# Graph attention on one core: mask transposes moved from TensorE to the DMA queue, VectorE's compares taken a quarter ahead

### What is the reference?

```python
x: (4096, 256) f32; adj: (4096, 4096) int32; W: (256, 256); a_l, a_r: (4, 64)
mask = A + eye(n) > 0
Wh = (H @ W).reshape(n, 4, 64)
sl = einsum('nhd,hd->nh', Wh, a_l);  sr = einsum('nhd,hd->nh', Wh, a_r)
e = leaky_relu(sl[:, :, None] + sr.T[None, :, :], 0.2)
e = where(mask[:, None, :], e, -inf)
alpha = softmax(e, axis=2)
out = elu(einsum('nhm,mhd->nhd', alpha, Wh).reshape(n, 256))
result = layernorm(x + out)
```

### What was edited?

- The mask bytes are laid out so that two neighbouring bytes make a 16-bit element, and the DMA queue of SyncE transposes them, two DMAs for each column block, straight into `mask` (every second 16-bit element of a row). TensorE's transposes and VectorE's copy out of PSUM are gone. VectorE's cast now writes 0xA0 or 0 itself, so that no AND is needed. A load of `adj` is two DMAs.
- `pair` is split into `signs` (the negatives) and `positive`. VectorE makes its compares for the next quarter between the two, one quarter ahead. ScalarE may overwrite the compare bytes once `signs` is done.
- TensorE takes the negative masks of a quarter first, after `signs`, and then the positive ones; before, the two alternated.
- In a row block 91 instead of 95 of the 128 compares are ScalarE's; in the last row block 83 instead of 82.

```diff
-    SHARE = ((7, 6, 6, 6), (6, 6, 6, 6), (6, 6, 6, 5), (6, 5, 6, 6))
-    SHARE_LAST = ((6, 6, 5, 5), (5, 5, 6, 5), (5, 5, 4, 5), (5, 5, 5, 5))
+    SHARE = ((6, 6, 6, 5), (6, 6, 6, 5), (6, 6, 6, 5), (6, 5, 6, 5))
+    SHARE_LAST = ((6, 6, 6, 5), (5, 5, 6, 5), (5, 5, 4, 5), (5, 5, 5, 5))
...
-    FLIP, EITHER = 0x80 * BYTES, 0xA0 * BYTES
-    EDGE_CODE = 0.9375
+    FLIP, EITHER = 0x80 * BYTES, 0xA0
...
-                sp.dma_start(adj_in[:, q % 2], src.rearrange("(p s) m -> p s m", s=SUB)).then_inc(adj_loaded[q % 2], 16)
+                rows_of = src.rearrange("(g p r) m -> g p r m", g=2, r=2)
+                for g in range(2):
+                    sp.dma_start(adj_in[:, q % 2, 2 * g:2 * g + 2], rows_of[g]).then_inc(adj_loaded[q % 2], 16)
+
+            def turn_mask(c, q):
+
+                sp.wait_ge(bytes_ready, NB * c + (q + 1))
+                sp.sem_inc(mask_free, 1)
+                by = adj_by[:, q % 2, :].bitcast(U16).rearrange("p (g m) -> p g m", g=2)
+                to = mask[:, c & 1, q, :].bitcast(U16).rearrange("p (b g n) -> p b g n", b=SUB, g=2)
+                for g in range(2):
+                    sp.dma_start_transpose(to[:, :, g, :], by[:, g, :]).then_inc(mask_landed[q % 2], 16)
...
                 load_adj(*divmod(q + 2, NB))
+                turn_mask(0, q)
...
             load_res(0)
+            sp.wait_ge(wh_done, NB)
+            sp.sem_inc(mask_free, 1)
 
             def during(c, more):
 
                 first = isinstance(c, int) and c == 0
                 last = isinstance(c, int) and c == NB - 1
+                if not last and not first:
+                    sp.wait_ge(signs_ready, NQ * H * c)
+                    sp.sem_inc(mask_free, 1)
                 if not last:
                     load_adj(c + 1, 2)
+                    turn_mask(c + 1, 0)
                     load_adj(c + 1, 3)
+                    turn_mask(c + 1, 1)
...
+                    turn_mask(c + 1, 2)
...
+                if not last:
+                    turn_mask(c + 1, 6)
+                if more:
                     load_adj(c + 2, 1)
+                if not last:
+                    turn_mask(c + 1, 7)
...
-            def turn_mask(c, q):
-
-                pe.wait_ge(bytes_ready, NB * c + (q + 1))
-                start = isinstance(c, int) and c == 0
-                if not start:
-                    pe.wait_ge(mask_ready, NB * c + (q - 1))
-                elif q >= 1:
-                    pe.wait_ge(mask_ready, q)
-                bank = rb[:, 1, :] if start else tb[:, q % 2, :]
-                by = adj_by[:, q % 2, :].bitcast(F32).rearrange("p (s w) -> p s w", s=SUB)
-                for s in range(SUB):
-                    last = nc.tensor.transpose(bank[:, s * P:(s + 1) * P], by[:, s, :], ident[:])
-                last.then_inc(mask_turned, 1)
-
-            def unit(c, h, prep):
+            def unit(c, h):
 
                 u = H * c + h
                 for k in range(NQ):
-                    if prep and k % 2 == 0:
-                        turn_mask(c + 1, (NQ * h + k) // 2)
-                    pe.wait_ge(pair_ready, NQ * u + (k + 1))
+                    pe.wait_ge(signs_ready, NQ * u + (k + 1))
                     if isinstance(c, int) and u == 0:
                         pe.wait_ge(parts_ready, QB * (k + 1))
                     by = [m.bitcast(F8).rearrange("p (q b s j) -> p q b s j", q=QB, b=SUB, s=SUB)
@@ -355,11 +368,14 @@
                         pe.wait_ge(acc_free, u - 1)
                     pe.sem_inc(quarter_begun, 1)
                     begun = set()
-                    for s in range(SUB):
-                        for q in range(QB):
-                            for b in range(SUB):
-                                for i in range(2):
-                                    bank, col = sums(h, s, i)
+                    for i in (1, 0):
+                        if i == 0:
+                            pe.wait_ge(pair_ready, NQ * u + (k + 1))
+                            pe.sem_inc(quarter_begun, 1)
+                        for s in range(SUB):
+                            bank, col = sums(h, s, i)
+                            for q in range(QB):
+                                for b in range(SUB):
...
-                    act.wait_ge(pair_ready, NQ * (h - 1) + k + 1)
+                    act.wait_ge(signs_ready, NQ * (h - 1) + k + 1)
...
-                act.wait_ge(pair_ready, g - (NQ - 1))
+                act.wait_ge(signs_ready, g - (NQ - 1))
...
             def bytes_free(c, q):
 
-                dve.wait_ge(adj_loaded[q % 2], 16 * (4 * c + (q // 2 + 1)))
+                dve.wait_ge(adj_loaded[q % 2], 32 * (4 * c + (q // 2 + 1)))
                 if not isinstance(c, int) or NB * c + q >= 2:
-                    dve.wait_ge(mask_turned, NB * c + (q - 1))
+                    dve.wait_ge(mask_landed[q % 2], 32 * (4 * c + q // 2))
 
             def to_bytes(q):
 
-                nc.vector.tensor_scalar(adj_by[:, q % 2, :].bitcast(F8).rearrange("p (m s) -> p s m", s=SUB), adj_in[:, q % 2], 0.0,
-                                        EDGE_CODE, ALU.is_le, ALU.subtract, saturate=False).then_inc(bytes_ready, 1)
+                nc.vector.tensor_scalar(adj_by[:, q % 2, :].rearrange("p (g m r) -> p g r m", g=2, r=2),
+                                        adj_in[:, q % 2].rearrange("p (g r) m -> p g r m", g=2), 0.0, float(EITHER),
+                                        ALU.is_gt, ALU.mult).then_inc(bytes_ready, 1)
 
             def cast_adj(c, q):
                 bytes_free(c, q)
                 to_bytes(q)
 
-            def take_mask(c, q):
-
-                dve.wait_ge(mask_turned, NB * c + (q + 1))
-                bank = rb[:, 1, :] if isinstance(c, int) and c == 0 else tb[:, q % 2, :]
-                nc.vector.tensor_scalar(mask[:, c & 1, q, :], bank.bitcast(U32), EITHER, None,
-                                        ALU.bitwise_and).then_inc(mask_ready, 1)
-
             def add_own(c):
 
-                dve.wait_ge(mask_ready, NB * c + (c + 1))
+                dve.wait_ge(mask_landed[0], 32 * (4 * c + (c // 2 + 1 if isinstance(c, int) else 4)))
+                dve.wait_ge(mask_landed[1], 32 * (4 * c + ((c + 1) // 2 if isinstance(c, int) else 3)))
                 diagonal = mask[:, c & 1, c, :]
                 nc.vector.tensor_tensor(diagonal, diagonal, own[:].rearrange("p s n -> p (s n)"), ALU.bitwise_or).then_inc(own_added, 1)
                 dve.wait_ge(own_added, c + 1)
                                                    255.0, ALU.is_le, ALU.mult)
                 last.then_inc(cmp_dve, 1)
 
-            def pair(c, h, k):
+            def signs(c, h, k):
 
                 g = NQ * (H * c + h) + k
                 dve.wait_ge(cmp_act, g + 1)
                 dve.wait_ge(cmp_dve, g + 1)
-                dve.wait_ge(mask_ready, NB * c + QB * (k + 1))
+                for landed in mask_landed:
+                    dve.wait_ge(landed, 32 * (4 * c + (k + 1)))
                 if not isinstance(c, int) or g >= NQ:
                     dve.wait_ge(quarter_done, g - (NQ - 1))
                 m = mask[:, c & 1, QB * k:QB * (k + 1), :].rearrange("p q n -> p (q n)")
                 nc.vector.scalar_tensor_tensor(out=pairs[k][1], in0=sgn[:, k, :], scalar=FLIP, in1=m,
                                                op0=ALU.bitwise_xor, op1=ALU.bitwise_and).then_inc(signs_ready, 1)
-                dve.wait_ge(signs_ready, g + 1)
+
+            def positive(c, h, k):
+
+                dve.wait_ge(signs_ready, NQ * (H * c + h) + k + 1)
                 nc.vector.tensor_scalar(pairs[k][0], pairs[k][1], FLIP, 2, ALU.bitwise_and,
                                         ALU.logical_shift_right).then_inc(pair_ready, 1)
+
+            def pair(c, h, k):
+                signs(c, h, k)
+                positive(c, h, k)
...
                     if k % 2 == 0 and prep:
                         bytes_free(c + 1, t)
-                    compare(c, h, k)
+                    if h == 0 and k == 0 and not isinstance(c, int):
+                        add_own(c)
+                    signs(c, h, k)
+                    if (h, k) != (H - 1, NQ - 1):
+                        compare(c, h + (k + 1) // NQ, (k + 1) % NQ)
+                    elif not isinstance(c, int) or c < NB - 1:
+                        compare(c + 1, 0, 0)
+                    positive(c, h, k)
                     whole = sums_of(c, h, k, K_ADD, LATE_ADD)
                     if whole is not None:
                         add_sums(*whole)
                     if k % 2 == 0 and prep:
                         to_bytes(t)
-                    if k % 2 == 1 and t == 0:
-                        take_mask(c, NB - 1)
-                    elif k % 2 == 1 and prep:
-                        take_mask(c + 1, t - 1)
-                    if h == 0 and k == (1 if isinstance(c, int) else 0):
+                    if k == 1 and h == 0 and isinstance(c, int):
                         add_own(c)
```

(24 more changed lines are left out.)

### Where does the old version spend its time?

How to read it: one execution, slowest core, us unless ns; L and a number is a source line. 1 busy time by engine, 2 the same in 40 slices (tenths; PEclk the granted TensorE clock), 3 DMA queues, 4 the chain that set the end, 5 groups by cost and what they waited for, 6 DMA issues and landing times.

```text
span 685.1 us, 21228 instructions
## 1 busy us (share of the span) xinstructions
PE 576.9 (84%) x8675; PEld 561.5 (82%) x8675; DVE 614.0 (90%) x1014; ACT 562.3 (82%) x1016; POOL 80.8 (12%) x60
## 2 busy tenths in 40 slices
PE   3978236899979969996999789996999699997991
PEld 3856136899978969996999789996999699997991
DVE  3587799798897999999999999999999999999984
ACT  1466799677778996999699988998799889989862
POOL 2647587000000000000000000000000000000000
PEclk9988657899999989998999989998999899999996
DMA  7885322343444444544654445444554535101000
GB/s 262 220 287 149 130 61 63 113 143 105 138 136 146 146 139 149 170 140 126 187 160 126 149 133 162 141 134 148 178 162 124 157 115 183 67 11 57 9 2 32
DMA packets 51789, 90.11 MB, mean 132 GB/s; under 512 B 2000, under 2 KB 14800, under 8 KB 51696
## 3 DMA queue, kind: packets, MB, share of 16 engines
q1 hardware_dynamic: 47472, 84.48, 40.2%
q10 hardware_dynamic: 4224, 4.19, 1.7%
HBM read 84.41 MB, written 4.26 MB: 129 GB/s over the span
## 4 chain that ended last, share of the span: by engine, by line
issue 84%; DVE 7%; PE 3%; DMA 3%; POOL 1%; ACT 1%; SPq 0%; POOLq 0%; DVEq 0%
DVE store_parts L777 3%; PE acc L405 2%; DMA adj_in<-in_adj 2%; POOL store_parts L320 1%; DMA bits<-in_x 1%; DVE bits L627 1%; DVE adj_by L586 1%; PE tb L379 1%; DVE wmax L728 1%; DVE mask L709 0%; ACT y L484 0%; DVE mask L597 0%; ACT y L512 0%; SPq L215 0%; PE acc L388 0%
## 5 line engine op out<-in xcount | busy, mean ns | idle before, releaser
L366 PE MATMUL acc<-store_parts,bits 128*128 128x130 f16 x8192 | 502.7, 224 | 40.6 <-issue 25.3
L366 PEld LDWEIGHTS acc<-store_parts,bits 128*128 128x128 fp8e4 x8192 | 495.5, 99 | 45.0 <-issue 44.2
L454 ACT ACTIVATE sgn<-slb,slr 128x512 int8<-128x512 f32 x698 | 443.2, 724 | 10.2 <-DVE bits L630 6.4
L627 DVE SCALAR_TENSOR_TENSOR bits<-sgn,mask 128x1024 uint32<-128x1024 uint32 x128 | 158.1, 1235 | 19.9 <-ACT sgn L454 13.4
L614 DVE TENSOR_SCALAR sgn<-slb,nsr 128x512 uint8<-128x512 f32 x262 | 113.9, 480 | 0.3
L586 DVE TENSOR_SCALAR adj_by<-adj_in 128x2048 fp8e4<-128x2048 int32 x64 | 90.2, 1410 | 6.5 <-DMA adj_in<-in_adj 6.5
L630 DVE TENSOR_SCALAR bits<-bits 128x1024 uint32<-128x1024 uint32 x128 | 91.0, 711 | 4.4
L469 ACT ACTIVATE scratch<-acc,cn 128x130 f32<-128x130 f32 x128 | 46.7, 367 | 38.2 <-PE acc L366 38.2
L304 POOL TENSOR_TENSOR rstd<-var,half 128x4 f32<-128x4 f32 x8 | 9.2, 1156 | 552.5 <-DVE var L683 552.5
L340 PE MATMUL tb<-ident,adj_by 128*128 128x128 f32 x224 | 36.9, 291 | 29.9 <-issue 23.7
L340 PEld LDWEIGHTS tb<-ident,adj_by 128*128 128x128 f32 x224 | 25.5, 150 | 30.9 <-issue 30.9
(11 more groups left out here) (72 smaller groups left out, 202.2 us busy)
## 6 DMA issues: line engine op xcount, KB each, us to landing
adj_in<-in_adj SPq DMA_DIRECT2D x64, 1024.0 KB, 6.1
slb<-sl_rows SPq DMA_DIRECT2D x32, 256.0 KB, 6.4
bits<-in_x SPq DMA_DIRECT2D x8, 512.0 KB, 9.9
xin<-in_x SPq DMA_DIRECT2D x8, 512.0 KB, 3.5
out<-y ACTq DMA_DIRECT2D x8, 512.0 KB, 4.8
wext<-in_L_gnn_W SPq DMA_DIRECT2D x1, 256.0 KB, 2.8
mask<-in_L_gnn_a_l SPq DMA_DIRECT2D x1, 128.0 KB, 4.5
mask<-in_L_gnn_a_r SPq DMA_DIRECT2D x1, 128.0 KB, 6.1
```

The source lines that it names most:

```text
L366: last = nc.tensor.matmul(acc[:, bank, col:col + PW], by[i][:, q, b, s, :], parts[:, QB * k + q, b, h, i, :], start=first, stop=final, ski ...
L454: last = nc.scalar.activation(to[:, q, b, :], slb[:, h, :], ACT.Sign, bias=slr[:, QB * k + q, b, H + h:H + h + 1])
L627: nc.vector.scalar_tensor_tensor(out=pairs[k][1], in0=sgn[:, k, :], scalar=FLIP, in1=m, op0=ALU.bitwise_xor, op1=ALU.bitwise_and).then_inc ...
```

### What were the times without the change?

| what | value |
|---|---|
| time, median of 3 (lowest to highest) | 686.31 us (686.22 to 686.87) |
| the profiled execution: its time, its span | 686.94 us, 685.1 us |
| VectorE (DVE) busy | 614.0 us, 90% |
| TensorE (PE) busy | 576.9 us, 84% |
| ScalarE (ACT) busy | 562.3 us, 82% |
| GpSimd (POOL) busy | 80.8 us, 12% |
| granted TensorE clock, mean | 0.924 |
| DMA moved | 90.11 MB, 132 GB/s over the span |

### What happened to the run time?

Run time went down by 4.6%.

The changed kernel takes 655.09 us (median; 653.8 to 656.35) against 686.59 us of the kernel before beside it. The ratio is 0.954, with a 95% interval of 0.9519 to 0.956: 31.5 us less. The time and the forecast of 654 us agree; the reason that the forecast gave does not, as the experiments show.

What follows compares the result with a forecast made beforehand. VectorE was taken to bound before and after: net 3.6 us less work plus 0.5 us shorter waits, about 4 us a block. Over seven and a half blocks 30 us, plus about 3 from the opening: 654 us, range 637 to 688.

Steps and rivals of the forecast that it cites:

- VectorE is fullest, and keeps bounding: Row blocks: VectorE, busy 71.8 of each 75 us, 68.6 us of a block, bounds before and after the change.
- 5.5 us of reads off: Row block, VectorE: eight PSUM reads of 0.684 us go away, 5.5 us a block.
- 1.9 us of compares on: Row block, VectorE: four more compares of 0.480 us, 1.9 us a block.
- the 3.6 us forecast: Row block, VectorE: reads off less compares on, net 3.6 us less work, leaving 65.0 us.
- TensorE's idle time ahead of the transposes is the wait for VectorE's bytes: Row blocks, TensorE: 23.9 us idle in 4.2 blocks, mostly ahead of mask transposes, is waiting for VectorE's bytes.
- Comparing a quarter ahead shortens waits by 0.5 us: Row block: comparing a quarter ahead and starting TensorE on negative masks, 0.69 us earlier, shortens waits; 0.5 us allowed.
- The opening stage gives about 3 us: Opening stage: the same reads and transposes stand in its chain, so their removal gives about 3 us.
- the forecast had 30: Row blocks: 4 us less a block over seven and a half blocks, 30 us in all.
- The DMA queue takes the transposes; at 4 us each it would be the limit: DMA queue: sixteen 128 KB transposes a block fit; at 4 us each, an eighth takes over 10 us instead of 8.9.
- 1 us was estimated: DMA queue: at the loads' rate, a 128 KB transpose would need about 1 us.
- The slower outcome, with a block of 80 us: Row blocks: strided two-byte transposes at 4 us each make the kernel end near 745 us; chance of slower 0.18.

### Why was the prediction right in its time and wrong in its reason?

**Main cause of the outcome.** The kernel went from 686.6 to 655.1 us (ratio 0.954, 0.9519 to 0.956) because a row block went from 71.8 to 67.6 us. Of the parts of the change, undone one at a time in the changed kernel, two carry time: with VectorE's eight PSUM reads a block put back it took 667.35 us (block 69.7 us), and with ScalarE's share put back from 91 to 95 compares 663.42 us (block 68.6 us). With TensorE's transposes put back the block stayed at 67.6 us (658.09 us in all), and with VectorE's old order as well (652.91 us). So what shows is VectorE's relief, 5.5 us of reads a block, which also paid for four more compares on VectorE and four fewer on ScalarE: 2.1 and 1.0 of the 4.2 us. It shows only together with the rest of the change, since relief of VectorE alone in the kernel before gave 0.3 us a block.

**"VectorE is fullest, and keeps bounding": this step failed.** The forecast took the engine with the largest busy share (71.8 of 75 us) as the limit of the kernel before. With 10 of VectorE's 33 compares a block left out of the kernel before, which took its busy time from 68.9 to 65.1 us a block, it took 680.59 us, ratio 0.9953, and the block 71.5 us: no limit. With TensorE's transposes left out instead, 682.49 us and 71.9 us; with both left out, 675.24 us and 71.0 us. In its place the runs point to a ring of waits over three engines, each of which holds the next:

- At each turn of its loop TensorE stood idle for 5.7 to 6.3 us. With the loop written out, and nothing else changed, that idle time was gone and the kernel took 679.22 us, a block of 70.2 us. The Trainium skill (Runtime: NRT & Kernel Launch, section Instruction fetch mechanics) says that a taken branch to a target outside the fetched window stalls until that code is loaded by DMA. The trace agrees as far as it can, with 5.87 us at one such edge that are gone without the jump; that the time is the loading's, no run shows.
- After that gap TensorE also ran slowly. The granted clock was 0.61 over the 5 us after it, between its two levels (0.50 is 1.2 GHz, 1.00 is 2.4 GHz), and 1.00 after that; the first 128 matmuls took 8.95 us and the next 128 took 7.54 us.
- ScalarE could not scale the sums of a block's first head until TensorE had done its four quarters: it waited 2.65 us for them in the kernel before, and 4.61 us when VectorE's compares were left out, so that this only moved a wait.

In the kernel before, one turn adds up so: TensorE restarts at 396.31 us, ScalarE is released at 414.11 (17.8 us), TensorE ends the block's last quarter at 454.32 + 7.76 = 462.08 (48.0 us, of ScalarE's compares, VectorE's combination and TensorE's last quarter), and restarts at 467.98 (5.9 us of jump): 71.7 us.

```profile
396.31 1.11 PE L340 MATMUL tb<-ident,adj_by 128*128 128x128 f32 x4 [5.87 <-issue]
397.21 8.95 PE L366 MATMUL acc<-store_parts,bits 128*128 128x130 f16 x128
...
406.44 7.54 PE L366 MATMUL acc<-store_parts,bits 128*128 128x130 f16 x128
...
414.11 0.37 ACT L469 ACTIVATE scratch<-acc,cn 128x130 f32<-128x130 f32 x1 [2.65 <-PE acc L366]
...
454.32 7.76 PE L366 MATMUL acc<-store_parts,bits 128*128 128x130 f16 x128
...
467.98 1.11 PE L340 MATMUL tb<-ident,adj_by 128*128 128x128 f32 x4 [5.90 <-issue]
```

The same three pieces, at the same edge, hardly change when work is left out of the kernel before: 18.4 + 47.4 + 5.7 us without the ten compares, 17.4 + 48.0 + 6.2 us without the transposes, and 17.6 + 47.2 + 6.4 us without both. In the second piece TensorE was idle for only some 1 us in the kernel before, but the piece stayed at 48.0 us without the transposes, so TensorE's work did not set it. In the first piece the clock stood against the relief: in all three of these kernels the granted clock was 0.50 over the 5 us after the restart, where it was 0.61 with all the work. That this ring is what set the block is read from the traces and fits the runs; a run that shortens one piece of it by a known amount is only the one without the jump, and of its 5.9 us 1.6 came out of the block.

**Why the sum came out right.** The forecast counted 5.5 us of reads off, 1.9 us of compares on, and 0.5 us for the order: 4.1 us a block, from 71.6 to 67.5. Measured were 71.8 and 67.6. The right number rests on errors that cancel. VectorE's busy time fell by more than the 3.6 us forecast (275.66 us in four blocks before, 253.55 after: from 68.9 to 63.4 us a block, so 5.5 us). Its cast got cheaper, from 1.382 to 1.224 us, 1.3 us a block, which the forecast held equal, and the new order saves 1.4 us of busy time (64.8 us a block with the old one). The reads in turn are 4.5 us of busy time a block, not 5.5, as successive instructions overlap (67.9 us with the reads put back). Against that, VectorE does not bound after the change either: its idle time, which the forecast let fall from 3.0 to 2.5 us a block, rose from 2.9 to 4.2 us. ScalarE is idle 4.6 us. The timeline of the changed kernel shows that these two now hold each other:

```profile
347.24 1.23 DVE L637 SCALAR_TENSOR_TENSOR bits<-sgn,mask 128x1024 uint32<-128x1024 uint32 x1 [1.81 <-ACT sgn L468]
...
387.67 1.06 ACT L492 ACTIVATE y<-y 128x1024 f32<-128x1024 f32 x1 [3.96 <-DVE y L673]
```

VectorE waits 1.81 us for ScalarE's signs in the middle of the block, then runs with little idle time up to its divide at 387.6 us, for which ScalarE's Exp has waited 3.96 us. Then ScalarE runs with 0.68 us of idle time until VectorE waits for it again. ScalarE no longer waits for TensorE's sums (no idle time before them between 275 and 575 us, against 11.1 us before). That fits what single parts cost: with VectorE's eight reads (5.5 us) put back the block grew by 2.1 us, and with four of ScalarE's compares left out, 2.9 us, it shrank by 1.0 us, to 646.99 us in all. A part of each piece of work stands in the ring, and none of them wholly.

**"TensorE's idle time ahead of the transposes is the wait for VectorE's bytes": misread.** Of the 23.9 us in 300 us that the forecast read so, 17.7 have the label "issue" and 6.3 that of a cast which had ended 8 us before. It is the turn of the loop, as said above: with the loop written out it was gone, though the bytes came as before.

**"Comparing a quarter ahead shortens waits by 0.5 us": not seen.** With the old order the changed kernel took 652.91 us, ratio to the kernel before 0.9534 against 0.954.

**"The opening stage gives about 3 us": too much.** The chain of waits reaches the first row block at 117.06 us instead of 117.70, 0.6 us earlier. The reads and transposes are gone there too, but a DMA transpose stands in the chain in their place, behind some 9 us in which SyncE issues loads and transposes:

```profile
37.80 5.94 DMA mask<-adj_by
```

VectorE's cast waited 9.9 us in all for such transposes, in two waits. What the opening gave too little (0.6 us of 3), the blocks and the end made up, with 31.2 us where the forecast had 30.

**"The DMA queue takes the transposes; at 4 us each it would be the limit": the queue took them, nearer to the edge than was said.** The queue's packets filled 69.3% of 653.3 us against 40.2% of 685.1 us, 177 us more of all 16 engines for 128 transposes, 1.4 us each where 1 us was estimated. The same transfers took less in two other kernels, 63.0% of 655.8 us with TensorE's transposes put back and 63.5% of 649.6 us with VectorE's old order, which is 1.1 us each; what makes the difference stays open. From 425 to 500 us the DMA engines were busy 92% of the time, 48% before. No engine's wait in the row blocks was put down to a transpose. The slower outcome, with a block of 80 us, did not come. Its sum was too low as well: two transposes at 4 us beside the 4.3 us that the engines were busy in an eighth of a block before (48% of 8.9 us) are 12.3 us an eighth, 98 us a block.

**What stays open.** Both reliefs in the kernel before gave a block of 71.0 us; the changed kernel with ScalarE's old share of compares had 68.6. Those 2.4 us, more than half of the 4.2, lie in what these two differ in: TensorE starting on the negatives and ScalarE being released by them, reads gone instead of compares, the cheaper cast, VectorE's order (which by itself cost nothing when undone), and a shorter jump (4.2 to 5.0 us idle in the changed kernel against 6.1 to 6.6). Undoing TensorE's order alone was not run, and why the jump takes a different time was not tested.

### What carries over to other kernels?

When every engine is busy for 90% or more of a stage, the fullest one need not be the limit: follow one period of the waits from a point back to itself, and price a change by the pieces that lie in that ring. Idle time that returns once per loop turn on one engine, with "issue" or a long finished engine as its releaser, is a candidate for the loop's own jump; writing out that one loop tests it cheaply. A forecast that hits the time is no proof of its mechanism: here the test that refuted it was to take work off the supposed limit in the kernel before.

### What did the hardware show that was not expected?

- The jump of TensorE's loop, of 16 quarters with 64 matmuls and 64 weight loads each, cost 5.7 to 6.3 us of idle time before the change, 4.2 to 5.0 us after it, and 2.4 to 2.9 us in the changed kernel with transposes put back on TensorE.
- A matmul of 128x128 by 130 columns took less time when eight in a row wrote the same sums than when negatives and positives alternated: at a granted clock of 0.95 to 0.98, 59.2 ns each (271.9 us for 4590) against 60.6 ns before (261.1 us for 4309). The order and the clock both differ between the two. At a granted clock of 1.00, and each time between two groups of transposes, 128 of them took 7.42 us in the new order (with TensorE's transposes put back in the changed kernel) and 7.54 us in the old one, so some 1 ns each is the order's.
- The cast of 128x2048 from int32 to bytes took 1.224 us where its output steps by two bytes, and 1.382 us where it wrote fp8 codes at a step of four. The type, the operations and the step changed together.
- DMA transposes of 128 KB from SBUF to SBUF, written in runs of 256 bytes with gaps, took about 1.4 us of all 16 engines, some 95 GB/s (16.8 MB in 177 us), and about 1.1 us, some 122 GB/s, in two kernels with the same transfers. The Trainium skill (DMA: Bandwidth & Descriptors, section Latency and other measured facts) gives an effective 261 GB/s for one kernel with a non-contiguous middle dimension; these traces show a third to a half of it, and here the measurement decides.
